# A one-core graph attention layer: step keys loaded by ScalarE's queue into nine places, the zero fill behind the node units, and work moved inside units

## The chip, the cores and the metric

The kernel runs on one core of one Trainium2 chip. The metric is the time of one execution on the device in microseconds (us), the median of several. The trace is of one execution of its own.

## The reference

N = 100000 nodes with 64 features, E = 50000 edges sorted by `dst`, 4 heads of 16.

```python
h = jnp.maximum(_layernorm(x, axis=-1), 0.0)
h = (h @ W_node).reshape(n, H, HD)
attn = a_src_node[src] + a_dst_node[dst] + edge_attr @ W_edge
attn = jnp.where(attn >= 0, attn, NEG_SLOPE * attn)
# softmax over the edges of one dst, messages h[src] * attn added up by dst
y = out + h.reshape(n, OUT_DIM)
return x + layernorm(y) * ln_gamma + ln_beta
```

`a_src_node` and `a_dst_node` are products of h with `attn_src` and `attn_dst`.

## The kernel before

The work has four stages, each in a fixed order on five engines that meet through semaphores.

**Units.** 85 units go through the same steps: 56 node units (128 partitions by 14 rows of x) and 29 edge units (14 tiles of gathered rows x[src], in tiles of 127 edges plus one shared row). `order` mixes them: positions 8 to 67 hold all node units and 12 edge units, positions 68 to 84 the other edge units. At position q VectorE (DVE) scales the product of unit q (L983 into `h_row` for nodes, L976 into `rows` for edges) and measures unit q+3 (`measure`, L953). ScalarE (ACT) copies the turned unit q+1 (L799), then makes `relu_row` of unit q+2 (14 ACTIVATEs, L806). TensorE (PE) turns unit q+1 (L596), then projects unit q (L607). turn(q+2) waits for relu_row of q+2, and copy(q+2) for turn(q+2), so ACT and PE form a ring. SyncE (SP) loads x three units ahead, stores `nodes_h` and `nodes_a` (L415, L417), and issues one zero fill of `out` (56 in all, 448 KB each, 896 packets of 512 bytes, L425). GpSimd (POOL) fetches x[src] tile by tile with indirect DMAs (L528, 394 of them), and between them ten `a_step` fetches from `nodes_a`, which wait for the stores of the nodes that they read.

**Finding the dst scores.** The edges need a_dst of their dst. A list of steps (node tile, edge tile) is cut into 74 blocks of 16 steps. For each block `load_local` spreads the step's local dst over 128 partitions (one DMA of 512 KB from `step_dst` into one of five places of `hot`, on SP's queue), `make_hot` compares it with the partition number in place (L1076), and PE multiplies 16 one-hot matrices with `split`, three bf16 parts of the node scores (L686). `halves` gives the positions: every fourth from 28 to 64 and then each from 69 to 80. Half n holds blocks 4(n-1) to 4n-1. Halves with n even are the first halves of a group: PE finds, then turns the next `a_step` (L672); DVE takes the sums, scans (`carry_found`, L1107) and makes `partial` (L1065), ACT casts `split` (L818, L822). In odd halves PE turns `found` first (L696), ACT copies it (L828), and DVE makes the lowest part (`split_low`, L1071). In both, DVE's order in the unit is scale, measure, make_hot, take_pair.

**Scores and softmax.** DVE builds `linked`, `same_first` and `same_last` (L1149 to L1154), adds scores, scans segment peaks; ACT makes the exponentials.

**Sums and end.** 29 chunks of 14 tiles: DVE multiplies terms (L1200), compares keys (`match_keys`, L1211, keys of a tile loaded by broadcast from `key_table`), PE sums tails (L765) and tiles (L784), DVE divides (L1230 to L1243), and POOL scatters tile by tile into `out` (394 indirect DMAs, L562), after the wait on `zeroed`. At last 56 y units: y_h, y_agg (what was scattered), and y_x are loaded, normalized and stored. A y unit waits until the chunks that it needs are scattered (L506).

## Time and profile before

| what | us |
|---|---|
| median of 3 runs | 1350.56 |
| lowest and highest | 1349.17, 1359.19 |
| the profiled execution's own time | 1357.88 |
| its span in the trace | 1356.1 |
| busy: DVE, POOL, PE, ACT | 1018.0, 844.7, 682.4, 637.7 |

Busy shares are averages over stages with different limits. The units take the first 679 us, scores and the first chunk the time to 744, sums go on to about 985, and the y units to the end; the scatters run from 744 to 1318 beside both. "idle before <-" names what an engine waited for; "issue" there means that the profile shows no releaser.

### The profile page before, as it was taken

The numbers are of one execution on the slowest core, as the hardware profiler recorded it, in microseconds if no ns is written. First come the engines' busy times: TensorE is split into PE (matmuls) and PEld (weight loads), VectorE is DVE, ScalarE is ACT, GpSimd is POOL, SyncE is SP. The second block draws the span as 40 slices with busy tenths as digits, with TensorE's granted clock in tenths as the row PEclk, the third lists the DMA queues.
The fourth block names the chain that finished last, engine by engine and source line by source line (L and its number), as shares of the span: only waits on it lengthen the run. The fifth ranks groups of instructions, "written<-read, shape, count | busy, mean of one in ns | idle before, by whom it ended". The sixth has DMA issues, their size and how long they took to land.

```text
span 1356.1 us, 17973 instructions
## 1 busy us (share of the span) xinstructions
PE 682.4 (50%) x5076; PEld 655.1 (48%) x5076; DVE 1018.0 (75%) x3025; ACT 637.7 (47%) x2331; POOL 844.7 (62%) x820
## 2 busy tenths in 40 slices
PE   2456866656566666566614999999930000000000
PEld 1456766555566656556614999999930000000000
DVE  4878766676766667767595778878858999999657
ACT  4458877666655565443601000000017777677435
POOL 5267777673561773777100888887877677776770
PEclk9869897777767776776765555555555555555555
DMA  3567997687777865665100112212267999999655
GB/s 101 157 193 237 281 294 218 193 276 249 232 246 251 247 215 154 198 228 180 50 27 29 58 60 71 73 59 71 61 221 257 348 348 357 354 354 345 235 204 184
DMA packets 157076, 268.35 MB, mean 198 GB/s; under 512 B 33836, under 2 KB 90053, under 8 KB 156976
## 3 DMA queue, kind: packets, MB, share of 16 engines
q1 hardware_dynamic: 120850, 211.57, 47.1%
q0 software_dynamic: 26656, 27.40, 7.8%
q10 hardware_dynamic: 9470, 28.23, 5.2%
q8 instruction: 41, 0.67, 0.2%
q14 instruction: 59, 0.48, 0.1%
HBM read 175.14 MB, written 94.65 MB: 199 GB/s over the span
## 4 chain that ended last, share of the span: by engine, by line
PE 30%; DVE 23%; POOL 17%; issue 13%; ACT 10%; DMA 5%; SPq 1%; DVEq 0%; POOLq 0%
POOL out_dram L562 17%; ACT relu_row L806 10%; PE psT L765 6%; PE psH L784 6%; PE psC L784 6%; DVE stats L953 6%; PE psT L596 5%; PE psH L607 3%; DVE hot L1076 3%; DVE h_row L983 2%; DMA nodes_a<-a_row 2%; PE psC L607 2%; PE psX L686 2%; DMA out_dram<-rows,scatter_idx 2%; DVE rows L976 2%
## 5 line engine op out<-in xcount | busy, mean ns | idle before, releaser
L562 POOL DMA_INDIRECT out_dram<-rows,scatter_idx x394 | 441.5, 1121 | 204.3 <-issue 131.7
L528 POOL DMA_INDIRECT rows<-in_x_dram,src_idx x394 | 379.5, 963 | 126.5 <-issue 119.2
L806 ACT ACTIVATE relu_row<-x_in,shift 128x64 f32<-128x64 f32 x784 | 193.1, 336 | 47.7 <-DVE var L959 46.4
L596 PE MATMUL psT<-ident,relu_row 128*128 128x128 f32 x589 | 118.5, 362 | 141.7 <-ACT relu_row L806 141.7
L596 PEld LDWEIGHTS psT<-ident,relu_row 128*128 128x128 f32 x589 | 93.0, 187 | 156.6 <-ACT relu_row L806 151.8
L799 ACT COPY relu<-psT 128x896 f32<-128x896 f32 (+1 forms) x85 | 76.3, 898 | 145.1 <-PE psT L596 142.5
L864 ACT COPY carry_row<-psT 14x68 f32<-14x68 f32 (+1 forms) x29 | 5.9, 205 | 268.8 <-PE psT L772 268.8
L607 PE MATMUL psC<-w_pair,relu 128*128 128x136 f32 (+1 forms) x672 | 120.0, 352 | 0.0
L607 PEld LDWEIGHTS psC<-w_pair,relu 128*128 128x128 f32 x672 | 117.6, 264 | 0.0
L607 PE MATMUL psH<-w_pair,relu 128*128 128x136 f32 (+1 forms) x674 | 108.0, 326 | 0.0
L607 PEld LDWEIGHTS psH<-w_pair,relu 128*128 128x128 f32 x674 | 105.4, 239 | 0.0
L953 DVE BATCH_NORM_STATS2 stats<-x_in 128x6 f32<-128x64 f32 x784 | 104.2, 210 | 0.0
L806 ACT ACTIVATE relu_row<-rows,shift 128x64 f32<-128x64 f32 x394 | 97.1, 336 | 4.6 <-DVE var L959 4.6
L765 PEld LDWEIGHTS psT<-same,rows 128*68 128x68 f32 x788 | 92.7, 233 | 12.6 <-issue 12.6
L765 PE MATMUL psT<-same,rows 128*68 128x1 f32 x788 | 92.3, 251 | 11.8 <-DVE same L1211 11.8
L686 PE MATMUL psX<-split,hot 128*128 128x12 bf16 x1184 | 43.6, 183 | 97.0 <-DVE hot L1076 94.9
L983 DVE TENSOR_TENSOR h_row<-psC,rstd 128x448 f32<-128x448 f32 x56 | 32.4, 620 | 77.1 <-issue 65.2
L784 PE MATMUL psC<-rows,same 128*128 128x68 f32 x396 | 88.2, 423 | 1.9 <-DMA rows<-carry_row 1.9
L686 PEld LDWEIGHTS psX<-split,hot 128*128 128x128 bf16 x1184 | 37.7, 104 | 105.6 <-DVE split L1071 51.9
L784 PE MATMUL psH<-rows,same 128*128 128x68 f32 x392 | 87.1, 422 | 1.8 <-DMA rows<-carry_row 1.8
L784 PEld LDWEIGHTS psC<-rows,same 128*128 128x128 f32 x396 | 86.2, 333 | 2.2 <-DMA rows<-carry_row 2.2
L784 PEld LDWEIGHTS psH<-rows,same 128*128 128x128 f32 x392 | 85.3, 333 | 1.9 <-DMA rows<-carry_row 1.9
(198 smaller groups left out, 1388.2 us busy)
## 6 DMA issues: line engine op xcount, KB each, us to landing
hot<-step_dst SPq DMA_DIRECT2D x74, 512.0 KB, 6.8
x_in<-in_x_dram SPq DMA_DIRECT2D x55, 448.0 KB, 4.8
nodes_h<-h_row SPq DMA_DIRECT2D x55, 448.0 KB
out_dram<-zeros SPq DMA_DIRECT2D x55, 448.0 KB
y_h<-nodes_h SPq DMA_DIRECT2D x55, 448.0 KB, 6.1
y_agg<-out_dram SPq DMA_DIRECT2D x55, 448.0 KB, 7.0
y_x<-in_x_dram SPq DMA_DIRECT2D x55, 448.0 KB, 5.2
out_dram<-y_out ACTq DMA_DIRECT2D x55, 448.0 KB, 6.7
```

Source lines behind the costliest of these rows:

```text
L528: nc.gpsimd.indirect_dma_start(out=to, out_offset=None, in_=table, in_offset=bass.IndirectOffsetOnAxis(ap=index, axis=0)).then_inc(done, 16)
L562: nc.gpsimd.indirect_dma_start(out=out[:, :], out_offset=bass.IndirectOffsetOnAxis(ap=scatter_idx[:, j:j + 1], axis=0), in_=rows[:, j, 0:F ...
L596: last = nc.tensor.transpose(psT[:, m * P:(m + 1) * P], flat(relu_row[:, q % 2, 2 * m:2 * m + 2, :]), ident[:, :])
L607: last = nc.tensor.matmul((psH, psC)[q % 2][:, col:col + (end - first) * G], relu[:, q % 2, m * P:(m + 1) * P], w_pair[:, side, first:end] ...
L686: last = nc.tensor.matmul(psX[:, bank + step * SPLIT * H:bank + (step + 1) * SPLIT * H], hot[:, b % LD_SLOTS, k * P:(k + 1) * P], split[:, ...
L765: last = nc.tensor.matmul(psT[0:G, U * (c % 2) + j:U * (c % 2) + j + 1], rows[:, U * c + j, :], same[:, c % SAME_SLOTS, j, P - 1:P], start ...
L784: last = nc.tensor.matmul((psC, psH)[c % 2][:, at_col(j):at_col(j) + G], same[:, c % SAME_SLOTS, j, :], rows[:, U * c + j, :], start=True, ...
L799: nc.scalar.copy(relu[:, q % 2, 0:n], psT[:, 0:n]).then_inc(turned_copied, 1)
L806: last = nc.scalar.activation(relu_row[:, q % 2, j, :], unit_slot(q)[:, j, :], ACT.Relu, bias=shift[:, q % 4, j:j + 1], scale=2.0)
L953: last = V.bn_stats(stats[:, s, j, :], at[:, j, :])
L983: V.tensor_tensor(h_row[:, s, part, :], ps, wide(part, F), ALU.mult)
L1076: V.tensor_scalar(hot[:, b % LD_SLOTS, :], hot[:, b % LD_SLOTS, :], count_f[:, 0:1], None, ALU.is_equal)\
```

## The change

1. The loads of step keys move from SP's queue to ACT's, behind `copy_turned(q+1)` and before `relu_root(q+2)`, in batches of four (one of eight at position 70). From half 11 on there are four more places (`more_hot`), which lie over x_in and h_row and so wait once for all node stores.
2. `make_hot` (and `split_low`) move to the head of a unit, before `scale(q)`.
3. The zero fills leave the node units: SP issues them behind the last node store, two at a time, each pair behind a count of `block_done` from 40 to 73.
4. `key_table`, `key_rows` and `keys` become fp32 (`key_b` and its cast go); a key load is 896 KB instead of 448. To make room `same` shares its place with y_x, y_out and y_sq, so the first y_x load waits for `summed`.
5. The masks (`link_segments`) are built at position 81 instead of behind the last unit. `localize` moves from position 11 to 16, the `step_row` fetches behind edge unit 3 instead of 1.
6. In the sums, chunk 0's keys are matched before the exponentials are waited for, its tails are scanned before terms(1), and PE sums chunk 0 before the tails of chunk 1.

```diff
+    MORE_SLOTS = 4
+    LINK_AT = 81
...
+        SPARE_FROM = 10
+        for n in range(2 * GROUPS + 2):
+            for b in half_blocks(n):
+                free = range(LD_SLOTS + (MORE_SLOTS if n > SPARE_FROM else 0))
+                s = min(free, key=lambda s: owner.get(s, -1))
+                place_of[b], ahead[b], owner[s] = s, owner.get(s, -1), b
...
                 if u >= 2:
                     store_nodes(u - 2)
-                    clear_out(u - 2)
...
+            for u in range(NU):
+                if u % 2 == 0:
+                    sp.wait_ge(block_done, min(BLOCKS, 40 + u * 34 // NU))
+                clear_out(u)
...
+                    if v == 0:
+                        sp.wait_ge(summed, SU)
...
+            def load_local(b):
+                if b == 0:
+                    act.wait_ge(local_stored, 16)
+                if place_of[b] >= LD_SLOTS and ahead[b] < 0:
+                    for s in range(2):
+                        act.wait_ge(h_stored[s], nodes_stored(NU - 1, s))
+                if ahead[b] >= 0:
+                    act.wait_ge(block_done, ahead[b] + 1)
+                act.dma_start(hot_tile(b), step_dst[b * BLK:(b + 1) * BLK, :].rearrange("k c -> (k c)").partition_broadcast(P))\
+                    .then_inc(local_in[place_of[b]], 16)
+            loads = {23: [1]}
+            for q, n in halves.items():
+                if n:
+                    loads[q + 1] = [n + 1] if n < SPARE_FROM else [n + 1, n + 2] if n == SPARE_FROM else [n + 2]
...
                 if q + 1 < UNITS:
                     copy_turned(q + 1)
+                for n in loads.get(q, []):
+                    for b in half_blocks(n):
+                        load_local(b)
                 if q + 2 < UNITS:
                     relu_root(q + 2)
...
             for q in range(UNITS):
+                if q in halves:
+                    t, second = divmod(halves[q], 2)
+                    if second and t < GROUPS:
+                        split_low(t)
+                    for b in half_blocks(halves[q]):
+                        make_hot(b)
                 scale(q)
...
+                if q == LINK_AT:
+                    link_segments()
...
             for c in range(SU):
-                if c + 1 < SU:
+                if c and c + 1 < SU:
                     take_tails(c + 1)
...
                 last.then_inc(summed, 1)
+                if c == 0:
+                    take_tails(1)
```

DVE, the find at position 44 before: behind the scale of the unit and the five small steps of `measure`, the one-hots, then the sums of the pairs.

```order
L976 TENSOR_TENSOR rows<-psH,rstd 128x476 x2
L953 BN_STATS stats<-x_in 128x6 x14
L955 SCALAR_TENSOR_TENSOR shift<-stats 128x14
L956 TENSOR_TENSOR spread<-stats 128x14
L957 TENSOR_TENSOR spread<-stats 128x14
L958 SCALAR_TENSOR_TENSOR spread<-spread 128x14
L959 TENSOR_TENSOR var<-spread 128x14
L1076 TENSOR_SCALAR hot<-hot,count_f 128x2048 x4
L1084 TENSOR_REDUCE partial<-psX 128x4x32 x2
L1107 SCALAR_TENSOR_TENSOR found<-keep,found,partial 128x128 x4
L1065 TENSOR_TENSOR partial<-psX,split 128x512
```

The same place in the changed kernel (L1111 is now `make_hot`).

```order
L1111 TENSOR_SCALAR hot<-hot,count_f 128x2048 x4
L1004 RECIPROCAL rstd<-std 128x14
L1013 TENSOR_TENSOR rows<-psH,rstd 128x476 x2
L990 BN_STATS stats<-x_in 128x6 x14
L992 SCALAR_TENSOR_TENSOR shift<-stats 128x14
L993 TENSOR_TENSOR spread<-stats 128x14
L994 TENSOR_TENSOR spread<-stats 128x14
L995 SCALAR_TENSOR_TENSOR spread<-spread 128x14
L996 TENSOR_TENSOR var<-spread 128x14
L1118 TENSOR_REDUCE partial<-psX 128x4x32 x2
L1133 SCALAR_TENSOR_TENSOR found<-keep,found,partial 128x128 x4
```

The four comparisons moved ahead of the scale; the rest kept its order. On ACT, at position 70 of the changed kernel, the batch of eight stands between the copy and the ACTIVATEs (L817 is `copy_turned`, L824 `relu_root`):

```order
L836 CAST split<-psX 128x512
L840 CAST split<-partial 128x512
L817 COPY relu<-psT 128x896
L858 DMA more_hot<-step_dst 128x2048 x4
L858 DMA hot<-step_dst 128x2048 x4
L824 ACTIVATE relu_row<-rows,shift 128x64 x14
L827 ACTIVATE std<-var,eps 128x14
```

No DMA stood there before. The first four are the blocks of half 11, which DVE needs at this same position.

## Rows read from the trace of the kernel before

**Rows 1.** The chain that ended last, its shares by engine.
```profile
PE 30%; DVE 23%; POOL 17%; issue 13%; ACT 10%; DMA 5%; SPq 1%; DVEq 0%; POOLq 0%
```
**Rows 2.** Scatters, line L562: count, ns min/median/max, first and last start.
```profile
L562 POOL DMA_INDIRECT out_dram<-rows,scatter_idx x394: 982/985/2615, 743.7 to 1317.8; - x197
```
**Rows 3.** Waits of SP's queue: us in total, times, longest.
```profile
SPq L506 <- POOLq L555: 59.0, 6, 15.0
```
**Rows 4.** The chain in order of time from 1317 us: start, us, what.
```profile
1317.83 5.54 DMA out_dram<-rows,scatter_idx
...
1323.80 9.92 DMA y_agg<-out_dram
```
**Rows 5.** Windows: busy us of PE, PEld, DVE, ACT, POOL, then PEclk, DMA share, GB/s.
```profile
200.00:510.00 310.00, 194.66 (x1577) 183.39 (x1576) 207.84 (x1039) 191.66 (x672) 184.66 (x193) 0.74 0.76 235
...
560.00:679.00 119.00, 73.63 (x791) 69.31 (x792) 83.52 (x310) 54.46 (x179) 68.62 (x70) 0.71 0.49 154
```
**Rows 6.** Timeline, an odd half (position 56): start, us, engine, line, operation, idle before.
```profile
431.82 0.98 PE L696 MATMUL psX<-ident,found 128*128 128x128 f32 x4
...
436.64 2.74 DVE L1076 TENSOR_SCALAR hot<-hot,count_f 128x2048 bf16<-128x2048 bf16 x4
...
437.53 2.51 PE L686 MATMUL psX<-split,hot 128*128 128x12 bf16 x64 [4.73 <-DVE hot L1076]
...
439.88 1.73 PE L596 MATMUL psT<-ident,relu_row 128*128 128x128 f32 x7
...
441.65 0.91 ACT L799 COPY relu<-psT 128x896 f32<-128x896 f32 x1 [8.23 <-PE psT L596]
```
**Rows 7.** Timeline, an even half (position 52).
```profile
407.50 1.61 DVE L1107 TENSOR_TENSOR_SCAN found<-keep,found,partial 128x128 f32<-128x128 f32 x4
...
409.94 0.62 ACT L822 CAST split<-partial 128x512 bf16<-128x512 f32 x1 [1.40 <-DVE partial L1065]
```
**Rows 8.** Timeline of ACT, relu_row of positions 71 (first) and 81 (last).
```profile
530.73 1.54 ACT L806 ACTIVATE relu_row<-rows,shift 128x64 f32<-128x64 f32 x6
...
654.68 3.45 ACT L806 ACTIVATE relu_row<-rows,shift 128x64 f32<-128x64 f32 x14
```
**Rows 9.** Timeline of DVE, the scale of a node unit at 192 us.
```profile
192.10 1.16 DVE L983 TENSOR_TENSOR h_row<-psC,rstd 128x448 f32<-128x448 f32 x2 [5.79 <-DMA nodes_a<-a_row]
```
**Rows 10.** The tile hot: its DMA issues (ns min/median/max) and landings.
```profile
L396 SPq DMA_DIRECT2D hot<-step_dst x74: 319/380/1650, 177.9 to 639.1; - x74
...
DMA to landing us min/median/max: 3.8/6.8/9.8
```
**Rows 11.** Timeline of ACT in the y units: a DMA issued beside an ACTIVATE.
```profile
1043.82 0.92 ACT L870 ACTIVATE y_sq<-psX 128x896 f32<-128x896 f32 x1 [1.53 <-DVE y_var L1286]
1043.85 0.34 ACTq L887 DMA_DIRECT2D out_dram<-y_out  x1
```
**Rows 12.** Windows (columns as rows 5): only zero fills move, then only key loads.
```profile
345.20:346.20 1.00, 1.00 (x7) 1.00 (x6) 0.96 (x4) 0.50 (x1) 0.00 (x0) 0.50 1.14 336
347.00:349.00 2.00, 2.00 (x17) 1.90 (x16) 0.80 (x2) 1.31 (x2) 1.39 (x3) 0.94 1.00 348
```
**Rows 13.** Timeline of POOL: the last tile fetched for edge unit 27.
```profile
641.41 0.95 POOL L528 DMA_INDIRECT rows<-in_x_dram,src_idx  x1 [0.30 <-issue]
```
**Rows 14.** Timeline of DVE: the measure of edge unit 27 begins.
```profile
663.73 1.86 DVE L953 BATCH_NORM_STATS2 stats<-rows 128x6 f32<-128x64 f32 x14
```
**Rows 15.** Timeline behind the units: masks begin, the scores begin; chunk 0.
```profile
678.40 0.68 DVE L1151 TENSOR_TENSOR linked<-dst_f 128x508 f32<-128x508 f32 x1
...
682.18 0.68 DVE L1163 TENSOR_TENSOR score<-e_score,psT 128x512 f32<-128x512 f32 x1
...
727.40 0.93 SPq L484 DMA_DIRECT2D rows<-carry_row  x1
...
732.03 6.22 PE L784 MATMUL psC<-rows,same 128*128 128x68 f32 x28
```
**Rows 16.** Key matching, line L1211.
```profile
L1211 DVE TENSOR_TENSOR same<-key_rows,keys x29: 418/2018/2025, 721.0 to 982.4; 128x1792 f32<-128x1792 bf16 x28, 128x256 f32<-128x256 bf16 x1
```

More of the change, by code:

```diff
@@ L98, in gnn_layer_kernel @@
         scatter_idx = sb("scatter_idx", [P, NT], i32)
-        keys = sb("keys", [P, NT], bf16)
+        keys = sb("keys", [P, NT])
         dst_f = sb("dst_f", [P, GR, P + 1])
@@ L197, in gnn_layer_kernel @@
         final = ExitStack()
-        key_rows = sb("key_rows", [P, 2, U, P], bf16, scope=final)
-        same = sb("same", [P, SAME_SLOTS, U, P], scope=final)
+        key_rows = sb("key_rows", [P, 2, U, P], scope=final)
+        sums = ExitStack()
+        same = sb("same", [P, SAME_SLOTS, U, P], scope=sums)
+        sums.close()
+        y_x = sb("y_x", [P, 3, U, F], scope=final)
+        y_out = sb("y_out", [P, 2, U, F], scope=final)
+        y_sq = sb("y_sq", [P, U, F], scope=final)
         carry_row = sb("carry_row", [U, 2, G], scope=final)
@@ L333, in flat, with half_blocks, hot_tile, uses @@
             return ap.rearrange("p r f -> p (r f)")
+        def half_blocks(n):
+            return range(4 * (n - 1), min(4 * n, BLOCKS)) if n else range(0)
+        SPARE_FROM = 10
+        place_of, owner, ahead = {}, {}, {}
+        for n in range(2 * GROUPS + 2):
[3 more added lines that the diff above has]
+                place_of[b], ahead[b], owner[s] = s, owner.get(s, -1), b
+        def hot_tile(b):
+            s = place_of[b]
+            return hot[:, s] if s < LD_SLOTS else more_hot[:, s - LD_SLOTS]
+        def uses(b):
+            return sum(1 for c in range(b + 1) if place_of[c] == place_of[b])
         def nodes_stored(u, s):
@@ L427, in clear_out @@
                     .then_inc(zeroed, 16)
-            quarters, quads = 0, 0
-            slots = sorted(halves)
+            quarters = 0
             for u in range(NU + 2):
@@ L453, in _ @@
                     quarters += 1
-                while 4 * quads < BLOCKS and u < NU and place[u] >= (slots[quads] + 2 if quads else 22):
-                    for b in range(4 * quads, 4 * quads + 4):
-                        load_local(b)
-                    quads += 1
                 if u == 9:
-                    sp.wait_ge(prep_taken, 1)
-                    sp.dma_start(key_table.rearrange("(g p) c -> p g c", p=P), key_b[:, :, :]).then_inc(keys_stored, 16)
-                if u == 16:
+                    sp.wait_ge(prep_ready, 1)
+                    sp.dma_start(key_table.rearrange("(g p) c -> p g c", p=P), key_f[:, :, :]).then_inc(keys_stored, 16)
+                if u == 18:
                     sp.wait_ge(local_ready, 1)
@@ L1114, in half_group @@
                     if t >= 1:
-                        find(t - 1, range(2, blocks(t - 1) // 2))
+                        for i in range(2, blocks(t - 1) // 2):
+                            take_pair(t - 1, i)
                         carry_found(t - 1)
```

92 lines of the change are left out of this document (37 added, 55 removed).

## The prediction

> **What bounds the kernel now.** I read the chain that ended last first. PE, DVE and POOL share it [rows 1], so no single engine bounds the program and it has to be read stage by stage. The end is POOL's: 394 scatters from 743.7 to 1317.8 [rows 2], that is 574.1 / 393 = 1.46 us apart, with 0.98 us in the instruction itself. 14 tiles make 20.4 us a chunk. The last scatter lands 5.54 us after it, and a y unit then waits for its y_agg [rows 4]. The y units had caught up before: SP waited 59.0 us for scattered chunks [rows 3]. So time behind 744 is (first scatter) + 574 + 38, and what shortens sums or y units alone is worth nothing, while every us by which the first scatter comes earlier is a us of the whole. The change must be priced by the 744 us ahead of it.
>
> In there the units are a ring: relu_row (3.45 us [rows 8]), PE's turn (1.73), ACT's copy (0.91 [rows 6]), 6.1 us a position where no find stands in it. At a find the ring breaks: PE has projected, has turned `found` by 432.8, then sits until 437.53 for the one-hots, and ACT's copy has waited 8.23 us when it starts [rows 6]. In the last edge units each position has a find: ten positions took 654.68 - 530.73 = 123.95 us [rows 8], 24.8 a pair (one even, one odd half), with DVE busy 83.5 of 119 us [rows 5].
>
> **The change part by part.**
>
> *One-hots at the head, odd halves.* The comparisons (2.74 us [rows 6]) now fall into DVE's wait for the projection. PE can find from 432.8 instead of 437.53: 4.7 us. Its second pair waits for the copy of `found`, 0.3 us. 4.4 us off the ring.
>
> *One-hots at the head, even halves.* Here DVE's chain ends last: one-hots 2.7, sums, scan 1.61, remainder, then ACT's cast at 409.94 [rows 7], behind which the next copy stands. Only the 2.7 us of the comparisons leave that chain.
>
> *Issuing on ACT.* A load needs 0.38 us of its queue (median; 0.32 to 1.65) [rows 10]; ACT's own stores need 0.34 us and are issued while an ACTIVATE runs [rows 11]. Four loads are 1.5 us; they start with the copy of 0.91 us, whose follower started 0.8 us behind it. So 0.7 us of each batch shows. From below the cost is nothing (ACT has slack), from above (4 x 1.65) - 0.8 = 5.8 us a batch. I take 0.7, as the row nearest in kind, rows 11, lies at the low end.
>
> *Node positions (finds 1 to 9).* Five odd ones give 4.4 - 0.7 = 3.7, four even ones 2.7 - 0.7 = 2.0: 18.5 + 8.0 = **26.5 us**.
>
> *Zero fills away.* They are one of three transfers of 448 KB that a node unit has. One stall of DVE by stores in such traffic is plain, 5.79 us at 192 [rows 9]; part of it is the usual wait for a projection, so I count three quarters, **4.3**. Other such delays I count as nothing. From below zero, as the same bytes move later; see the next part but one.
>
> *Last positions (halves 10 to 19).* DVE's work in a pair is 83.5/119 x 24.8 = 17.4 us. Its waits that stay are some 3 us (for the middle part of `split`, and for a projection that PE can start only after the previous find). 20.4 a pair instead of 24.8, five pairs: 22. Against it one start: half 11 is loaded at the position that uses it. Landing takes up to 9.8 us for four in a row [rows 10], of which some 4 would have passed anyway: 5.5 us lost with its issue. 16.5 to **17**. A second limit gives the same: POOL fetches without a pause there, its last tile of edge unit 27 goes out at 641.41 [rows 13] and lands some 4 us later (no load of rows 10 lands in under 3.8), and DVE used it at 663.73 [rows 14]. So no more than about 18 us can come out of this stretch, whatever DVE does, except by earlier nodes, with which POOL moves along.
>
> *The zero fills there.* 25 MB at 336 GB/s are 75 us, the four loads of a position 2.1 MB at 348 GB/s, 6.0 us [rows 12]. From position 70 to the first scatter (about 185 us) this is 75 + 51 for 34 blocks + some 25 for POOL's fetches, 151 in all: it fits, and the wait on `zeroed` costs nothing. What counts is whether the loads keep their place beside zero fills: they have some 10 us a position. I take the loads as on time; the other bound is a rival.
>
> The Trainium skill ("DMA: Bandwidth & Descriptors", queues, rings and completion order) says that each DMA engine takes turns between queues by whole packets of some 9 to 17 descriptors. By an estimate from that page a turn of 8 pieces of 4 KB would stand against 17 zero pieces of 512 bytes, and the loads would keep nearly 80% of the engines: 7.7 us a position, on time. No row here shows loads and zero fills on two queues.
>
> *Masks.* The stretch from 678.40 to 682.18 [rows 15] goes: **3.8 us**. At position 81 they fall into DVE's waits of about 4 us for projections; 1.0 us of them may show.
>
> *Chunk 0.* Its sums began at 732.03 behind the tails of chunk 1, though the carry had been sent at 727.40 [rows 15]. It takes 0.9 us to issue; the quickest landing of 512 KB is 3.8 us [rows 10], 1.5 of it for the bytes, which leaves 2.3 for a small one. So they can begin at 730.6: **1.4 us**. The earlier match of chunk 0 is made up by the later weights (2.0 us each way): 0.
>
> *fp32 keys.* A match takes 2.02 us for 1792 elements [rows 16], 1.13 ns each, so its bf16 inputs run at the one-element rate already, and fp32 has nothing to lose: 0. Were it twice as long, sums would take two us more a chunk, 11.5 against POOL's 20.4: hidden. The load of 896 KB takes about 5.5 us instead of 3.9 and has a chunk's time. The late y_x load is covered by the distance to the scatters [rows 3]: 0.
> The Trainium skill ("VectorE: DVE Perf Modes", the perf-mode tier table) gives tensor_tensor two elements a cycle with bf16 and one with fp32, which speaks against this edit. By it the match would double; the trace has it at the slow rate already, with an fp32 output, and hidden as it is neither changes the sum.
>
> *localize, step_row, key_b:* off every chain that I found; 0.
>
> **Sum:** 26.5 + 4.3 + 17 + 3.8 - 1.0 + 1.4 = 52.0 us. The profiled execution (span 1356.1, and 1.8 around it) goes from 1357.9 to 1305.9. The median of the runs lies 7.3 us below it: 1350.6 - 52.0 = **1298.6**. (A measurement here tells about 1% from no change.)
>
> **The rivals.**
>
> *A: PE keeps its faster clock.* The granted clock is 0.74 of full from 200 to 510 [rows 5], between the levels of 1.2 and 2.4 GHz. With its gaps at finds gone PE may stay at the upper level: a turn takes half of 1.73 us and a ring position 5.2 instead of 6.1. For some 20 positions that is 17 us more: 1282. For it: gaps of 4.7 us go nine times. Against: 0.71 at 560 to 679 with finds everywhere and PE as busy.
>
> *B: the loads come late beside the zero fills.* If the two queues share bytes evenly, four loads take 12 + 2 us; ten positions at 14 instead of 12.4 with the start stall. The last stretch then loses about 8 instead of giving 17: 1324. For it: rows 12 show either kind alone filling all engines. Against: loads are issued a position or more ahead.
>
> *C, slower than before: issuing on ACT blocks the ring.* Place: between copy and relu_row, 18 batches, about 14 of them on the ring. At i us an issue a batch costs 4i - 0.8. My 52.0 us are used up when 14 x 4 x (i - 0.38) = 52.0, i = 1.3 us. At the 1.65 us of rows 10 the time is 1298.6 + 71 = 1370. For it: the maximum exists, when SP's queue was full. Against: medians of 0.38 and 0.34.
>
> *D: scatters get slower.* If the fp32 match holds up one more scatter in each 9.4 us chunk of the sums by 0.7 us, that is 25 x 0.7 = 18 us on POOL: 1317.
>
> *E: the gain at finds is handed back,* since DVE ends last in odd halves too: nine times 2.0 (8.5 us less), and 10 us in the last stretch (7 less): 1314.
>
> **How the numbers follow.** Forecast 0.50 (its own range 1287 to 1310), A 0.16, B 0.13, E 0.10, D 0.05, C 0.06 spread from 1330 to 1370. The range 1276 to 1326 holds A to E but for their edges. More than 1% faster (below 1337): 0.92; within 1%: 0.05; slower: 0.03.
>
> **What would show it.** The first scatter at 691 instead of 743.7, and scatters still 574 us from first to last. Node positions: PE's wait for one-hots gone; the copy behind an odd half waiting under 4.5 us instead of 8.23. Relu_rows of positions 71 and 81 about 107 us apart. ACT's batch 1.5 us, relu_row 1.5 us behind the copy's start. Wrong: DVE waiting for landings of `hot` at more than one position (B), ACT issues above 1 us (C), a larger span of the scatters (D), clock above 0.8 from 200 to 500 (A), gains only in even halves (E).

## The result, and the profile after

| | before | after |
|---|---|---|
| median (least to most) of 4 runs, us | 1352.2 (1349.2 to 1359.2) | 1305.96 (1304.5 to 1306.6) |
| the profiled execution / its span | 1357.9 / 1356.1 | 1305.8 / 1304.0 |
| first scatter | 743.7 | 690.7 |
| first to last scatter | 574.1 | 576.0 |

The ratio is 0.9645 [0.9611, 0.9679]: 3.6% faster. The spans differ by 52.1 us, the medians by 46.2.

I read the views in the order of the prediction. First the shares of the chain that ended last in the changed kernel.

```profile
PE 28%; POOL 23%; DVE 16%; issue 14%; ACT 13%; DMA 4%; ACTq 1%; SPq 0%; DVEq 0%; POOLq 0%
```

DVE's share fell from 23 to 16% and POOL's rose from 17 to 23% [rows 1]: the chain runs less over DVE now, and in part over POOL's fetches of rows (L544), which have 5% of it. The scatters (count, ns min/median/max, first and last start), and the wait of SP's queue for them:

```profile
L578 POOL DMA_INDIRECT out_dram<-rows,scatter_idx x394: 980/982/4137, 690.7 to 1266.7; - x197
```
```profile
SPq L520 <- POOLq L571: 59.8, 7, 14.9
```

This is the same end as before, 53.0 us earlier and 1.9 us longer [rows 2], and the y units still wait 59.8 us for scattered chunks [rows 3]. Now an odd half, at the same position 56 as [rows 6] (start, us, engine, line, operation, idle before):

```profile
407.29 2.73 DVE L1111 TENSOR_SCALAR hot<-hot,count_f 128x2048 bf16<-128x2048 bf16 x4
...
408.85 1.01 PE L702 MATMUL psX<-split,hot 128*128 128x12 bf16 x32
...
411.13 0.56 ACT L846 COPY found_row<-psX 128x512 f32<-128x512 f32 x1
...
411.75 1.02 PE L702 MATMUL psX<-split,hot 128*128 128x12 bf16 x32 [1.89 <-ACT found_row L846]
...
412.61 0.96 PE L612 MATMUL psT<-ident,relu_row 128*128 128x128 f32 x7
...
413.61 0.91 ACT L817 COPY relu<-psT 128x896 f32<-128x896 f32 x1 [1.92 <-PE psT L612]
413.62 1.95 ACTq L858 DMA_DIRECT2D hot<-step_dst  x4
...
415.67 2.50 ACT L824 ACTIVATE relu_row<-rows,shift 128x64 f32<-128x64 f32 x10 [1.15 <-issue]
```

The one-hots start ahead of the scale, and PE begins its first pair while DVE still compares: the wait of 4.73 us is gone. The next pair now waits 1.89 us for ACT's copy of `found`, where the forecast had 0.3. The ring's copy has waited 1.92 us instead of 8.23. Under it stands what the change costs there: four loads take ACT's queue 1.95 us, and relu_row starts 1.15 us later than it could ("<-issue"). PE's turn took 0.96 us here and 1.73 in [rows 6]: the two halves do not have the same clock, which is taken up under the rivals.

The even half at position 52, against [rows 7]:

```profile
384.94 1.01 DVE L1118 TENSOR_REDUCE partial<-psX 128x128 f32<-128x384 f32 x2
385.63 1.10 PE L688 MATMUL psX<-ident,a_step 128*128 128x128 f32 x4 [4.09 <-DVE partial L1118]
...
385.99 1.61 DVE L1133 TENSOR_TENSOR_SCAN found<-keep,found,partial 128x128 f32<-128x128 f32 x4
...
388.42 0.62 ACT L840 CAST split<-partial 128x512 bf16<-128x512 f32 x1 [1.07 <-DVE partial L1100]
```

There PE has a new wait of 4.09 us: the third pair's turn stands behind DVE's sums. The waits of the whole program (us in total, times, longest). In the kernel before, PE's wait for one-hots was this:

```profile
PE psX L686 <- DVE hot L1076: 94.9, 23, 5.7
```

In the changed kernel it is 3.7 us for `hot` and 2.8 for `more_hot`, and these stand in the list:

```profile
PE psX L688 <- DVE partial L1118: 26.2, 8, 4.1
ACT relu_row L824 <- issue: 16.3, 15, 3.1
...
DVE same L1235 <- DMA key_rows<-key_table: 8.8, 17, 1.9
```

The loads on ACT's queue, beside [rows 10]: the issue (ns) and the landing (us) of `hot`. The 16 of `more_hot` have 488 ns at the median.

```profile
L858 ACTq DMA_DIRECT2D hot<-step_dst x58: 326/445/1440, 182.1 to 582.7; - x58
```
```profile
DMA to landing us min/median/max: 4.0/7.4/12.0
```
In the last edge units: relu_row of positions 71, 72 and 81, and one wait of PE (start, us):

```profile
496.70 3.45 ACT L824 ACTIVATE relu_row<-rows,shift 128x64 f32<-128x64 f32 x14
...
511.34 3.45 ACT L824 ACTIVATE relu_row<-rows,shift 128x64 f32<-128x64 f32 x14 [3.15 <-issue]
...
596.06 1.13 PE L688 MATMUL psX<-ident,a_step 128*128 128x128 f32 x4 [8.85 <-DMA a_step<-nodes_a,step_node]
...
606.18 3.45 ACT L824 ACTIVATE relu_row<-rows,shift 128x64 f32<-128x64 f32 x14 [0.86 <-DVE var L996]
```

Positions 71 and 81 are 109.5 us apart, before 123.95 [rows 8]. The batch of eight delays the second relu_row by 3.15 us, and PE stands once for 8.85 us, waiting for a gather by POOL. Behind the units, the first scores and chunk 0:

```profile
631.83 1.29 DVE L1199 TENSOR_TENSOR score<-e_score,psT 128x512 f32<-128x512 f32 x2 [0.84 <-PE psT L755]
...
676.86 0.93 SPq L498 DMA_DIRECT2D rows<-carry_row  x1
678.94 6.25 PE L800 MATMUL psC<-rows,same 128*128 128x68 f32 x28 [2.34 <-DMA rows<-carry_row]
...
690.65 4.14 POOL L578 DMA_INDIRECT out_dram<-rows,scatter_idx  x1 [64.04 <-DVE rows L1281]
```

The scores begin 0.8 us behind the end of the units (631.0), where it was 3.7, and PE begins 2.08 us behind the sending of the carry, where it was 4.63 [rows 15].

Placed by the start of relu_row at a position, the 52.1 us divide so (ACT's timelines; the first column tells what was forecast for the stretch, the gains are taken before rounding):

| stretch | forecast | before | after | gain |
|---|---|---|---|---|
| positions 0 to 28 | a part of 4.3 | 192.4 | 184.3 | 8.1 |
| positions 28 to 68 (finds 1 to 9) | 26.5 | 303.2 | 278.5 | 24.7 |
| positions 68 to 71 | | 19.0 | 18.2 | 0.9 |
| positions 71 to 81 | 17 | 124.0 | 109.5 | 14.5 |
| position 81 to the end of the units | -1.0 | 23.8 | 24.8 | -1.0 |
| end of the units to the first scatter | 5.2 | 65.2 | 59.7 | 5.6 |
| first to last scatter | 0 | 574.1 | 576.0 | -1.9 |

The rest is 0.3 us where the first relu_row starts and 1.0 in the tail behind the last scatter.

### The profile page after: what moved, and what is told of

Same layout as the page of the kernel before. It is cut to its first block, busy times and chain, and to the rows that moved or that the text cites. A ratio compares the mean times of both kernels' runs of the same rounds, so it can differ in the third digit from the quotient of the medians.

```text
span 1304.0 us, 17977 instructions
## 1 busy us (share of the span) xinstructions
PE 667.4 (51%) x5076; PEld 644.4 (49%) x5076; DVE 1020.2 (78%) x3024; ACT 638.6 (49%) x2331; POOL 847.8 (65%) x820
## 4 chain that ended last, share of the span: by engine, by line
PE 28%; POOL 23%; DVE 16%; issue 14%; ACT 13%; DMA 4%; ACTq 1%; SPq 0%; DVEq 0%; POOLq 0%
POOL out_dram L578 18%; ACT relu_row L824 13%; PE psC L800 6%; PE psH L800 6%; PE psT L781 6%; POOL rows L544 5%; PE psT L612 5%; DVE stats L990 4%; PE psH L623 2%; DMA out_dram<-rows,scatter_idx 2%; DVE h_row L1020 2%; PE psC L623 1%; ACTq L858 1%; DVE rows L1013 1%; DMA y_agg<-out_dram 1%
## 5 line engine op out<-in xcount | busy, mean ns | idle before, releaser
L544 POOL DMA_INDIRECT rows<-in_x_dram,src_idx x394 | 379.2, 963 | 126.6 <-issue 119.8
L824 ACT ACTIVATE relu_row<-x_in,shift 128x64 f32<-128x64 f32 x784 | 193.2, 335 | 45.7 <-DVE var L996 41.1
L612 PE MATMUL psT<-ident,relu_row 128*128 128x128 f32 x589 | 115.3, 355 | 147.7 <-ACT relu_row L824 147.7
L612 PEld LDWEIGHTS psT<-ident,relu_row 128*128 128x128 f32 x589 | 90.2, 182 | 162.5 <-ACT relu_row L824 157.7
L817 ACT COPY relu<-psT 128x896 f32<-128x896 f32 (+1 forms) x85 | 76.2, 897 | 101.2 <-PE psT L612 101.2
L623 PE MATMUL psH<-w_pair,relu 128*128 128x136 f32 (+1 forms) x674 | 114.5, 340 | 0.0
L623 PEld LDWEIGHTS psH<-w_pair,relu 128*128 128x128 f32 x674 | 111.8, 252 | 0.0
L623 PE MATMUL psC<-w_pair,relu 128*128 128x136 f32 (+1 forms) x672 | 108.7, 329 | 0.0
L623 PEld LDWEIGHTS psC<-w_pair,relu 128*128 128x128 f32 x672 | 106.3, 242 | 0.0
L824 ACT ACTIVATE relu_row<-rows,shift 128x64 f32<-128x64 f32 x394 | 97.2, 335 | 18.5 <-issue 11.7
L1020 DVE TENSOR_TENSOR h_row<-psH,rstd 128x448 f32<-128x448 f32 x56 | 32.3, 619 | 52.4 <-issue 37.9
L1235 DVE TENSOR_TENSOR same<-key_rows,keys 128x1792 f32<-128x1792 f32 (+1 forms) x29 | 57.1, 1970 | 9.2 <-DMA key_rows<-key_table 8.8
```

Of the source, the lines that this page charges most:

```text
L544: nc.gpsimd.indirect_dma_start(out=to, out_offset=None, in_=table, in_offset=bass.IndirectOffsetOnAxis(ap=index, axis=0)).then_inc(done, 16)
L612: last = nc.tensor.transpose(psT[:, m * P:(m + 1) * P], flat(relu_row[:, q % 2, 2 * m:2 * m + 2, :]), ident[:, :])
L623: last = nc.tensor.matmul((psH, psC)[q % 2][:, col:col + (end - first) * G], relu[:, q % 2, m * P:(m + 1) * P], w_pair[:, side, first:end] ...
L817: nc.scalar.copy(relu[:, q % 2, 0:n], psT[:, 0:n]).then_inc(turned_copied, 1)
L824: last = nc.scalar.activation(relu_row[:, q % 2, j, :], unit_slot(q)[:, j, :], ACT.Relu, bias=shift[:, q % 4, j:j + 1], scale=2.0)
L1020: V.tensor_tensor(h_row[:, s, part, :], ps, wide(part, F), ALU.mult)
```

## The experiments

Times are medians with the least and the most; "ratio" is against the kernel before on the same chip, whose median beside these runs lay at 1350.8 to 1354.5 us; so ratios compare better than medians. "28 to 68" and the like are positions, read as in the table.

**The kernel before, once more.**

> The kernel before, unchanged, for a second trace. Theory: its profiled execution was some 6 us above its runs through stalls that vary from one execution to the next, so the second has a shorter node stretch (relu_row of position 68 at 503 to 508 us instead of 511.7) and a span of 1348 to 1352. Rival (profiling adds the same to each execution of this kernel): 1355 to 1357 again.

1355.75 us, span 1354.0; relu_row 28 to 68 took 301.0 and 71 to 81 121.9. One more execution can't say which of the two it is; all executions of this kernel lie between 1347 and 1359. The stretches from 28 on differ by some 2 us from the first execution, and smaller differences of single stretches aren't read below. Positions 0 to 28 vary more: 192.4 and 196.7 in these two. They are taken up under the zero fills.

**One-hots back behind scale and measure, all else as changed.**

```diff
-                if q in halves:
-                    t, second = divmod(halves[q], 2)
-                    if second and t < GROUPS:
-                        split_low(t)
-                    for b in half_blocks(halves[q]):
-                        make_hot(b)
                 scale(q)
...
                 if q in halves:
-                    half_group(*divmod(halves[q], 2))
+                    t, second = divmod(halves[q], 2)
+                    if second and t < GROUPS:
+                        split_low(t)
+                    for b in half_blocks(halves[q]):
+                        make_hot(b)
+                    half_group(t, second)
```

> The changed kernel, but with the one-hots and split_low back behind scale and measure, where the kernel before has them; everything else as changed. My theory: the move of the one-hots gave about 25 us between positions 28 and 68 and 15 us from position 71 to 81, so the time goes from 1306 back to 1340 to 1348, PE waits for one-hots again at each find and relu_row 28 to 68 takes about 303 us instead of 278. Rival (the gain at the finds came from loads on ACT's queue and from traffic that is gone): under 1318.

1360.9 (1352.6 to 1365.9), ratio 1.0045 [1.0016, 1.0074]. The whole gain is gone, and a little more; the theory had expected 1340 to 1348. 28 to 68 took 316.7, which is 38.2 more than with the heads and 13.5 more than before; 71 to 81 took 125.1. PE's waits for one-hots come to 95.4 us again, 94.9 before:

```profile
PE psX L702 <- DVE hot L1111: 74.2, 23, 5.4
...
ACT relu_row L824 <- issue: 21.8, 18, 4.2
PE psX L702 <- DVE more_hot L1111: 21.2, 7, 4.9
```

So the place of the comparisons is worth some 55 us beside the rest of the change (1360.9 - 1306.0; 54 by the ratios). The 13.5 us by which 28 to 68 is longer than before are, over nine batches, 1.5 us a batch. The loads on ACT are the edit that stands on the ring there, but others are in this kernel too, so that cause is argued and not shown by it.

**The kernel before, with the one-hots (and split_low) at a unit's head alone.** No other part of the change is in it.

```diff
                 for i in pairs:
-                    make_hot(GB * t + 2 * i)
-                    make_hot(GB * t + 2 * i + 1)
-                for i in pairs:
                     take_pair(t, i)
...
                 elif t < GROUPS:
-                    split_low(t)
...
             for q in range(UNITS):
+                if q in halves:
+                    t, second = divmod(halves[q], 2)
+                    if second and t < GROUPS:
+                        split_low(t)
+                    n = halves[q]
+                    for b in range(4 * (n - 1), min(4 * n, BLOCKS)) if n else []:
+                        make_hot(b)
                 scale(q)
```

> The kernel before with one part of the change alone: one-hots and split_low at the head of a unit, loads still on SP's queue with five places, zero fills in the units. Theory (the order on DVE is what gives at the finds): positions 28 to 68 take 262 to 272 us instead of 303; from 71 to 81, where a load is issued only when the find ahead is done, a position is bound by find, load and comparison and stays near 12 us. In all 1312 to 1325. Rival (the heads need the loads on ACT's queue): 28 to 68 stays above 295 us, the time above 1340.

1308.7 (1305.0 to 1309.4), ratio 0.9684 [0.9658, 0.9710], which overlaps with that of the whole change; the theory had expected 1312 to 1325. 28 to 68 took 274.5, 4 us less than with the loads on ACT; 71 to 81 took 107.3, no more than with the nine places, where it had expected some 120. Here the five places refilled by SP keep up: DVE waits for them 6.2 us in all.

```profile
PE psX L686 <- DVE hot L1076: 13.7, 14, 2.5
```

That is PE's wait for one-hots, us in total, without any other edit. The longest single wait is another, 13.4 us for a gather of a_step. What the rest of the change adds on top is mainly behind the units: the end of the units to the first scatter took 65.2 here (as before) and 59.7 in the changed kernel.

**The changed kernel's loads behind relu_row, up to position 64.**

```diff
-                for n in loads.get(q, []):
+                early = q >= 65
+                for n in loads.get(q, []) if early else []:
...
                     relu_root(q + 2)
+                for n in loads.get(q, []) if not early else []:
+                    for b in half_blocks(n):
+                        load_local(b)
```

> The changed kernel, but up to position 64 ACT issues its four loads behind relu_row instead of ahead of it. Theory: each of those nine batches holds relu_row back by about 1 us (relu_row waited 16.3 us on issue in all), so 6 to 9 us come off: 1297 to 1300. Rival (ACT has slack at those positions, since the copy behind waits for PE anyway): 1305 to 1307.

1295.4 (1295.2 to 1296.7), ratio 0.9583 [0.9547, 0.9618]: 10.6 us better than the change by the medians and 8 by the ratios, whose intervals just touch. 28 to 68 took 271.3 instead of 278.5. These 7.2 us lie where the edit acts; 3.2 more are in 71 to 81, which it does not touch and where executions differ by as much. ACT at the place that answers to the odd half above:

```profile
408.74 0.91 ACT L817 COPY relu<-psT 128x896 f32<-128x896 f32 x1 [1.92 <-PE psT L612]
409.55 1.06 ACT L824 ACTIVATE relu_row<-rows,shift 128x64 f32<-128x64 f32 x4
410.39 0.33 ACTq L858 DMA_DIRECT2D hot<-step_dst  x1
410.51 0.57 ACT L824 ACTIVATE relu_row<-rows,shift 128x64 f32<-128x64 f32 x2
410.76 0.45 ACTq L858 DMA_DIRECT2D hot<-step_dst  x1
```

The batch is now issued beside the running ACTIVATEs: relu_row starts 0.81 us behind the copy's start instead of 2.06, and its 14 ACTIVATEs end 3.44 us later, as without issues among them (3.45). Beside relu_row the issue was free; ahead of it it wasn't.

**The zero fills back in the node units.**

```diff
                     store_nodes(u - 2)
+                    clear_out(u - 2)
...
-            for u in range(NU):
-                if u % 2 == 0:
-                    sp.wait_ge(block_done, min(BLOCKS, 40 + u * 34 // NU))
-                clear_out(u)
```

> The changed kernel, but with one zero fill issued behind each unit's node stores again. My theory: positions 0 to 28 lose the 8 us that they had won, later node positions some 4 us, and the last edge positions win some 3 us since the loads of hot have the DMA engines for themselves: 1312 to 1318. Rival (the zero fills behind the units cost at the end what they gave ahead): 1300 to 1306.

1310.7 (1306.7 to 1314.9), ratio 0.9693 [0.9649, 0.9738], which overlaps with that of the change. 28 to 68 took 279.7 (278.5 with the fills moved), 71 to 81 105.4 (109.5), and the first scatter came at 694.7. Of the 4.0 us by which it is later, 0 to 28 alone has 7.1, and 71 to 81 gives 4.1 back.

What 0 to 28 shows of the fills has to be read with PE's granted clock, which differs there between executions. By the clock from 85 to 205 us, kernels without fills in the units fall in two groups: at 0.93 to 0.97 (the changed kernel and four of this section) the stretch took 183.9 to 185.9 us, at 0.86 to 0.88 (four others) 190.0 to 191.6. One kernel's row at each level, the changed one first, then the one with a_step earlier, whose edit comes later in the program (columns as [rows 5]):

```profile
85.00:205.00 120.00, 88.31 (x690) 83.05 (x689) 90.24 (x524) 101.86 (x353) 90.75 (x96) 0.93 0.73 217
```
```profile
85.00:205.00 120.00, 91.25 (x656) 86.62 (x656) 86.55 (x503) 97.33 (x337) 90.97 (x96) 0.86 0.70 208
```

This kernel had 0.86 and took 191.4, inside the lower group; the one with heads alone, fills in the units too, had 0.93 and took 190.2, some 5 above its group. So the fills cost between nothing and 5 us there, and that kernel differs from the group in `localize` and the `step_row` fetches too.

**The a_step gathers of groups 8 and 9 one edge unit earlier.**

```diff
-    fetch_at = {6: [0], 9: [1], 11: [2], 14: [3], 17: [4], 21: [5, 6, 7], 24: [8], 26: [9]}
+    fetch_at = {6: [0], 9: [1], 11: [2], 14: [3], 17: [4], 21: [5, 6, 7], 23: [8], 25: [9]}
```

> The changed kernel, but the last two a_step fetches stand one edge unit earlier in POOL's order. Theory (the last finds are held by POOL: PE waited 8.9 us for the last a_step, and edge unit 27 was measured 6.7 us behind its last fetch): that wait goes, and the measure of edge unit 27 takes over, so 3 to 6 us come off: 1300 to 1303. Rival (DVE's work is the limit there and the wait is made up for later): 1305 to 1307.

1304.4 (1302.4 to 1308.6), ratio 0.9663 [0.9633, 0.9694]. The wait of 8.9 us is gone, and 71 to 81 took 104.8 us, 4.7 less than in the changed kernel. But kernels that have the wait took 105.2 (a third pair ahead) and 106.2 (loads behind relu_row) as well, so what it is worth by itself lies between 0 and 5 us, and the median doesn't show it.

**A third pair ahead of measure, in even halves.**

```diff
-                        for i in range(2, blocks(t - 1) // 2):
+                        for i in range(3, blocks(t - 1) // 2):
...
                 scale(q)
+                if q in halves and halves[q] % 2 == 0 and halves[q] > 0 and blocks(halves[q] // 2 - 1) > 4:
+                    take_pair(halves[q] // 2 - 1, 2)
```

> The changed kernel, but in even halves DVE takes the third pair between scale and measure, so that PE can turn a_step earlier (PE waited 26.2 us for DVE's partial there in eight halves). Theory (in even halves DVE's chain of measure, scan and remainder ends last, PE's wait beside it costs nothing): PE's wait falls to under 8 us and the time stays within 3 us, 1303 to 1309. Rival (this wait is why even halves gave less than forecast): 1290 to 1297.

1313.4 (1307.2 to 1315.8), ratio 0.9733 [0.9707, 0.9759]: slower than the change, and above the 1303 to 1309 of the theory. PE's new wait went as meant, and came back on ACT:

```profile
PE psX L688 <- DVE partial L1118: 4.5, 8, 1.4
```
```profile
ACT split L840 <- DVE partial L1100: 33.5, 10, 4.0
```

The second wait was 11.6 us in the changed kernel. In even halves DVE's chain ends last whatever stands first on it, and with PE's wait gone nothing was won; 28 to 68 took 283.5 against 278.5. So the rival is out. Why it was 5 us worse, and not the same, was not tried.

**Keys in bf16 again.** The three tables and the cast are as before; the place shared by `same` stays.

```diff
-    key_table = nc.dram_tensor("key_table", [GR * P, P], f32, kind="Internal").ap()
+    key_table = nc.dram_tensor("key_table", [GR * P, P], bf16, kind="Internal").ap()
...
-        keys = sb("keys", [P, NT])
+        keys = sb("keys", [P, NT], bf16)
...
-        key_rows = sb("key_rows", [P, 2, U, P], scope=final)
+        key_rows = sb("key_rows", [P, 2, U, P], bf16, scope=final)
```

> The changed kernel, but keys, key_rows and key_table in bf16 as before (with the cast). Theory: a match takes 2.02 us either way, the first to the last scatter stays 574 to 578 us, the time 1304 to 1307; DVE's waits for key loads (8.8 us) go. Rival (fp32 keys cost something on the path): 1300 or less, by a shorter span of the scatters.

1306.5 (1300.0 to 1311.3), ratio 0.9670 [0.9627, 0.9713]. First to last scatter took 574.9 instead of 576.0, and DVE's wait for key rows fell from 8.8 to 1.2 us. The two differ in nothing but the keys and their cast, by 1.1 us. The four executions with bf16 keys (two of the kernel before, heads alone, this one) had 574.1 to 575.8 us of scatters, the nine with fp32 keys 575.9 to 578.0. With fp32 the match itself takes the same:

```profile
L1235 DVE TENSOR_TENSOR same<-key_rows,keys x29: 418/2025/2058, 666.6 to 929.9; 128x1792 f32<-128x1792 f32 x28, 128x256 f32<-128x256 f32 x1
```

2.025 us against 2.018 [rows 16]. The distance of the two means (575.1 and 576.6) is 1.5 us. So the fp32 keys cost some 1 to 1.5 us, not by the match itself; that it is the later landing of their loads is the likely reading of DVE's wait, and is not shown apart.

**Three of these together:** loads behind relu_row up to 64, a_step earlier, and chunk 0 matched behind the weights of the scores instead of ahead of them.

```diff
-            match_keys(0)
             for g in range(GR):
...
                 V.memset(score[:, g, :, 0:1], 0.0).then_inc(weights_ready, 1)
+            match_keys(0)
```

> The changed kernel with three edits: batches behind relu_row up to position 64 (as in e3), the last two a_step fetches one edge unit earlier (as in e5), and chunk 0's keys matched behind the weights instead of ahead of them. Theory (the first gives 7 to 10 us, the second leaves POOL's last fetches as the limit and gives 0 to 3, the third gives the 1.9 us that the match put in front of the weights): 1290 to 1295, end of units to first scatter 58 us instead of 59.7. Rival (execution to execution spread hides the last two): 1295 to 1298, no shorter from units to scatter.

1298.3 (1287.9 to 1302.5), ratio 0.9582 [0.9542, 0.9623]. The end of the units to the first scatter took 56.3 instead of 59.7, so the early match had cost 3.4 us, nearly twice what was expected of it: from the first score to the sending of the carry 41.6 us instead of 45.0. (It was 41.6 in all three kernels with this edit, and 43.2 to 45.6 in those with the early match.) By the ratio the three edits together gave no more than the first alone, and the median lies above the 1290 to 1295 of the theory. 71 to 81 took 102.2, but two units later the measure of edge unit 27 waited 7.49 us for its rows; POOL's last tile for it, that measure on DVE, then ACT:

```profile
605.30 0.95 POOL L544 DMA_INDIRECT rows<-in_x_dram,src_idx  x1 [0.30 <-issue]
```
```profile
610.90 1.87 DVE L994 BATCH_NORM_STATS2 stats<-rows 128x6 f32<-128x64 f32 x14 [7.49 <-DMA rows<-in_x_dram,src_idx]
```
```profile
606.39 0.91 ACT L817 COPY relu<-psT 128x896 f32<-128x896 f32 x1 [1.18 <-PE psT L612]
613.63 3.45 ACT L824 ACTIVATE relu_row<-rows,shift 128x64 f32<-128x64 f32 x14 [6.34 <-DVE var L1000]
```

This is the second limit of the prediction (POOL's gathers), met here since 28 to 68 took only 267.9 and the units came to POOL's rows earlier. 71 to 84 took 126.2 us, 15.1 less than the 141.3 before, though DVE could give more.

**The same, with the last batches behind relu_row too, but for that of position 70.**

```diff
-                early = q >= 65
+                early = q == 70
```

> e11, but the batches from position 71 on stand behind relu_row as well (the batch of eight at 70 stays ahead). Theory (there a load is needed one position later; 4 us later issue makes DVE wait for landings): DVE waits for hot rise from 10 us to 20 us and more, and from 71 to 81 nothing is won: same as e11 or up to 8 us slower. Rival (relu_row held by the issue is what counts there too): 4 to 8 us faster than e11.

1295.6 (1290.8 to 1300.3), ratio 0.9583 [0.9551, 0.9616]. 71 to 81 took 108.3 instead of 102.2, since the loads come late (the kernel of the three edits had 4.9 us in the first row's place and 3.4 in the second's):

```profile
DVE more_hot L1115 <- DMA more_hot<-step_dst: 9.5, 7, 2.8
PE psX L702 <- DVE more_hot L1115: 7.2, 7, 2.2
```

But 81 to 84 fell from 24.0 to 17.9: the rows of edge unit 27 were waited for in either case (7.5 and 1.4 us). At the end of the units the two differ by 3.5 us, less than they do in 0 to 28 (191.6 at the lower clock, 185.9 at the higher), where they are alike.

**The three together, with the gathers for a_step 6 and 7 in the middle of edge unit 22,** behind seven of its tiles, so that POOL fetches rows where it stood and waited for node stores.

```diff
+                    if s == 22 and j == U * s + 7:
+                        fetch_steps([6, 7])
                     fetch(raw(s)[:, j - U * s, :], x[:, :], src_idx[:, j:j + 1], gathered[s])
```

> e11, but POOL fetches seven tiles of edge unit 22 before a_step 6 and 7, in the 9 us in which it waited for the last node stores. Theory (POOL's last fetches are the limit at the end of the units: edge unit 27 is measured 3.5 us behind its last fetch): that distance grows to 8 us and more, and 2 to 6 us come off e11. Rival (the finds on DVE are the limit): within 2 us of e11.

1292.9 (1290.8 to 1303.0), ratio 0.9582 [0.9544, 0.9621]. The wait that stood at 613.63 is 1.04 us here, and 71 to 84 took 119.4:

```profile
608.10 0.91 ACT L823 COPY relu<-psT 128x896 f32<-128x896 f32 x1 [0.43 <-PE psT L618]
610.04 3.45 ACT L830 ACTIVATE relu_row<-rows,shift 128x64 f32<-128x64 f32 x14 [1.04 <-DVE var L1006]
```

So POOL's gathers were the limit there: with the a_step gathers moved, the stretch gives 6.8 us more. The ratio does not tell this kernel from the two ahead of it, nor from the one that only moved the loads behind relu_row: all four are at 0.958. Of them I would keep the last, whose median is the lowest, knowing that its interval overlaps with theirs.

## Why the prediction was right, and where it was not

**The price read from the stretch ahead of 744** held. The first scatter came at 690.7 (forecast 691), scatters lasted 576.0 us (forecast 574), and the forecast of 52.0 us met 52.1 between the two profiled executions. That closeness is partly luck: positions 0 to 28 gave 3.8 us more than forecast, with a higher clock, and three stretches behind them 1.8 to 2.5 us less.

**The step that failed is the last one, from the profiled execution to the median.** I took 7.3 us off, as the median before lay that much below its profiled execution. This offset belonged to one execution of the kernel before, not to the program: the changed kernel's profiled execution, 1305.8, lies at its median, 1305.96. With four runs the median before is 1352.2, and medians differ by 46.2 us, 5.8 less than the sum. That is the distance of 1306.0 from 1298.6, with the 1.6 us by which the median before moved from three runs to four.

**One-hots in odd halves:** forecast 18.5 us for five, measured 19.8 (the step of relu_row over the find, 60.9 against 41.1 us for the five). With the batch behind relu_row the five took 37.7, so the comparisons gave 23.2 where 22.0 (5 times 4.4) was forecast, and the batches took 3.4 back where 3.5 was forecast (single executions, whose stretches vary by some 2 us). In single halves it looks otherwise. At position 56 the second pair waits 1.9 us for `found` and not 0.3, and the batch costs 1.15 us and not 0.7. That wait is no loss, though: ACT copies `found` behind relu_row, 3.55 us after relu_row's start before and 3.56 after, and PE merely comes to it earlier, since its projection went faster (before, then after):

```profile
428.24 3.78 PE L607 MATMUL psH<-w_pair,relu 128*128 128x136 f32 x16
```
```profile
406.57 2.00 PE L623 MATMUL psH<-w_pair,relu 128*128 128x136 f32 x16
```

The prediction counted no gain by the clock in these halves; see rival A.

**One-hots in even halves:** forecast 8.0 us for four, measured 5.6 (52.5 against 46.9). DVE's chain does end last there, as the prediction had it; the kernel with a pair taken out of PE's wait showed it from the other side. The kernel with the loads behind relu_row tells how the missing 2.4 us divide: the four took 44.4 us there, so the comparisons took 8.1 us out of the chain where 10.8 (4 times 2.7) was forecast, and the batches cost 2.5, where 2.8 was forecast. The chain was the term that missed.

**Issuing on ACT,** forecast 0.7 us a batch, 6.3 for the nine. Moving the batches behind relu_row gave 7.2 us between 28 and 68, 0.8 a batch: the net size was near. Its parts were not: a batch takes 1.95 us of the queue and not 1.5, and relu_row starts 1.15 us late in the odd half shown. My row [rows 11] was of the right kind of instruction in another place: it showed an issue beside a running ACTIVATE, where it is hidden; the change issues ahead of the ACTIVATEs, between a copy and its follower, where only the copy covers it. Rival C, with 1.3 us an issue and a time above the one before, fell; its place was right. With the one-hots behind, the stretch lost 13.5 us against before, which is the direction of C at 1.5 us a batch; an issue of 1.3 us would have made it 4.4.

**The zero fills,** forecast 4.3 us, were worth between 0 and 5 by the experiment, which does not settle the size. The 8.1 us that 0 to 28 gained between the two profiled executions are no measure of it: up to 6 of them are the higher clock of that one execution after (0.93 beside 0.89). The wait on `zeroed` cost nothing, as forecast.

**The last positions,** forecast 17 us (107 apart), gave 14.5 (109.5). The missing 2.5 us are within what single executions differ by there (104.8 to 109.5 in kernels that are nearly alike). Two things speak for a real part: the wait of 8.85 for the a_step gather, which the prediction did not name (with it gone 104.8 us, though 105 to 106 with it in other executions), and the batch of eight. In half 11 DVE waited four times for more_hot, 5.2 us in all, where the forecast had 5.5 with the issue; that the batch delayed relu_row by 3.15 us stands beside this wait and is not added to it. The second limit, POOL's gathers of rows, was real: 15.1 us from 71 to 84 in the kernel that met it, and 21.9 (141.3 - 119.4) once the gathers were moved.

What the prediction did not see is that the nine places are not needed for it. The kernel before with only the comparisons moved took 107.3 us there, so five places refilled by SP's queue were enough.

**Masks, chunk 0:** forecast 5.2 us behind the units and 1.0 lost at position 81; measured 5.6 from the end of the units to the first scatter, and 1.0 lost from 81 to the end of the units, though this stretch took 23.2 to 25.0 us in kernels with the masks at either place that did not wait for rows there. The parts were not what I had said. The masks gave 2.9, less than 3.8, since the scores now wait for PE. PE starts 2.55 us sooner behind the carry, not 1.4. And the match ahead of the weights, which I had put at zero as "made up", holds up the exponentials' first user: putting it back gave 3.4 us. Between first score and carry nothing changed in the sum (45.2 and 45.0), so the rest of the new order, which scans the tails of chunk 0 alone there, must have won about as much as the match lost; that part was not run by itself.

**fp32 keys:** forecast 0, measured 1 to 1.5 us, and not by the match, which took 2.025 us beside 2.018 with bf16: one rate for both. The Trainium skill ("VectorE: DVE Perf Modes", the perf-mode tier table) gives tensor_tensor two elements a cycle for bf16 operands. The prediction took this for a match with bf16 inputs and an fp32 output, and said that by it the match would double. It didn't; but no run here has a match that is bf16 throughout, so the table's bf16 entry itself is not tested.

**The rivals.** A (faster clock): PE's granted clock from 200 to 510 was 0.78 against 0.74 [rows 5], so it did not come for some 20 positions.

```profile
200.00:510.00 310.00, 203.94 (x1705) 194.13 (x1705) 226.36 (x1129) 206.56 (x721) 175.46 (x183) 0.78 0.62 193
```

But at the five odd finds it did. From relu_row to relu_row over position 56 (columns as [rows 5]), before and after:

```profile
429.29:442.46 13.17, 8.31 (x93) 7.76 (x92) 8.32 (x31) 4.94 (x19) 5.63 (x6) 0.63 1.04 333
```
```profile
407.57:415.67 8.10, 5.95 (x100) 5.63 (x98) 7.68 (x32) 5.03 (x19) 1.89 (x2) 1.00 0.71 225
```

The granted clock (0.50 is 1.2 GHz and 1.00 is 2.4 GHz) has a mean over the five of 0.67 before and 0.90 after, at even finds it is 0.66 and 0.69, between finds 0.77 and 0.77. All kernels with the one-hots at the head have 0.81 or more at odd finds, those without 0.67 or less. What PE did before is what A names: in the one case it sat 4.73 us for one-hots at position 56, in the other it did not. The turn of 0.96 us instead of 1.73 puts this at some 0.8 us a find that has it, an estimate, so a few of the 19.8 us of the odd halves are the clock's. How much exactly was not tried apart.

B (loads late beside the fills): DVE waited 5.2 us for more_hot, all of it in half 11, and 1.4 us for hot, so the loads kept their place.

```profile
DVE more_hot L1111 <- DMA more_hot<-step_dst: 5.2, 4, 3.0
```

With the fills elsewhere 71 to 81 was 4.1 us shorter, at the edge of what single executions differ by. The 16 loads of more_hot are all issued beside fills; their landing with the fills, then with the fills in the node units:

```profile
DMA to landing us min/median/max: 4.2/7.3/10.6
```
```profile
DMA to landing us min/median/max: 3.8/6.3/8.4
```

The Trainium skill ("DMA: Bandwidth & Descriptors", queues, rings and completion order) has the engines take turns by whole packets, from which I had estimated that the loads keep nearly 80%. Landings that grow from 6.3 to 7.3 us, and not to double, agree with it. D (slower scatters) took 1 to 1.5 us and not 18. E (handed back on DVE) fell in odd halves: DVE does not end last there.

## What to carry to other kernels

Ask of each instruction in front of a wait whether it needs what is waited for: the comparisons moved ahead of the scale gave 42 us of 1351 by themselves, and without them the rest of the change gained nothing. Price a DMA's issue by where it stands on its engine: behind the ACTIVATEs it was hidden, ahead of them a batch of four showed 1.15 us in the half shown, and 0.8 in the mean of nine. And never take the offset of one profiled execution from its median over to another kernel; compare like with like and let the offset be part of the range.

## What the runs showed of the hardware that I had not expected

- A load's issue took as long on ACT's queue as it can on SP's: 0.445 us at the median on ACT's, 0.380 on SP's in the kernel before [rows 10], but 0.444 on SP's in the one with heads alone (below). The engine's next ACTIVATE waited for the batch. Issued while ACTIVATEs ran, it delayed none.

```profile
L396 SPq DMA_DIRECT2D hot<-step_dst x74: 319/444/1498, 174.9 to 580.5; - x74
```

- The time of one kernel goes loosely with the mean clock that the execution was granted. Of the last kernel's six runs the one of 1290.8 us had 0.645 and the one of 1302.95 us 0.632, but one of 1300.8 us had the same 0.643 as one of 1293.7; of the kernel with the one-hots behind, 1352.6 us had 0.640 and 1365.9 us 0.628. Part of it is the stretch from 85 to 205 us shown above, with 0.93 or 0.86 in the same code. What decides between the two, and whether the clock is what made the long runs long, was not found. A gain of 4 us in one stretch can't be read from medians that vary by this.
- The first scatter took 4.14 us of POOL, the median one 0.98; in the kernel before the third was the longest, with 2.62. Why was not tried.
